# Moving the one-hot pieces and the unsplit buckets in the first edge layer of a graph network

### What does this kernel compute?

```python
def layer0(x, edge_row, edge_col, edge_vals, kernel, bias):   # edge_row = src, edge_col = dst
    h = x @ kernel                                            # 3125 x 256
    msgs = edge_vals[:, None] * h[edge_col]
    agg = jax.ops.segment_sum(msgs, edge_row, num_segments=3125)
    return jax.nn.relu(agg + bias)

x = _layernorm(x + layer0(x, src, dst, edge_weight, L0_gnn_kernel, L0_gnn_bias), axis=-1)
```

### Which lines change?

The unsplit buckets were 6 and 18 on ScalarE and 12 and 23 on VectorE; they become 4, 8, 16 and 20, all on ScalarE. VectorE's three one-hot pieces move from b = 0, 1, 3 to b = 0, 4, 8. Buckets 4, 8, 16 and 20 are those at b = 4 and b = 8 of the two halves. Two of the six normalization parts move by one bucket.

```diff
-WHOLE0 = ((6, 18), (12, 23))
+WHOLE0 = ((4, 8, 16, 20), ())
...
-        fin_at = dict(zip([6, 8, 9, 11, 14], range(fin.parts - 1))) | {18: fin.parts - 1}
+        fin_at = dict(zip([6, 7, 9, 10, 14], range(fin.parts - 1))) | {18: fin.parts - 1}
...
-                    if nxt and b in (0, 1, 3):
-                        edges_onehot(*nxt, {0: 0, 1: 1, 3: 2}[b])
+                    if nxt and b in (0, 4, 8):
+                        edges_onehot(*nxt, b // 4)
```

### Where does the old version spend its time?

The page is one execution under the profiler, slowest core; times in us unless marked ns, Lnnn a source line. Parts: engine busy times, 40 slices in busy tenths (PEclk is TensorE's granted clock), DMA queues, the critical chain, the costliest instruction groups (busy, mean ns, idle before and its releaser), DMA issues. The chain is left out here.

```text
span 1769.9 us, 43046 instructions
## 1 busy us (share of the span) xinstructions
PE 1445.2 (82%) x12379; PEld 1313.9 (74%) x12379; DVE 1348.4 (76%) x2845; ACT 945.4 (53%) x1849; POOL 539.6 (30%) x571
## 2 busy tenths in 40 slices
PE   2898779999999855999999999869999799996000
PEld 1454579999999834898889889659999699995000
DVE  5998279999999795888888888465665577777165
ACT  0222568888888643776777777534444444443000
POOL 2000200000000112887888888530000000002384
PEclk9999989999999976999999999889999899998555
DMA  2200033323333002222222222000000000002222
GB/s 65 70 0 0 12 120 107 107 107 108 107 106 109 32 0 89 95 90 94 90 93 90 92 90 82 1 1 0 0 0 0 1 0 0 0 1 53 39 68 65
DMA packets 57605, 96.67 MB, mean 55 GB/s; under 512 B 19249, under 2 KB 31809, under 8 KB 57559
## 3 DMA queue, kind: packets, MB, share of 16 engines
q1 hardware_dynamic: 52157, 92.33, 15.1%
q0 software_dynamic: 4672, 3.55, 0.9%
q10 hardware_dynamic: 729, 0.25, 0.1%
HBM read 89.25 MB, written 6.82 MB: 54 GB/s over the span
## 5 line engine op out<-in xcount | busy, mean ns | idle before, releaser
L1145 PE MATMUL sums<-hs,kept 125*125 125x260 f32 x2500 | 386.5, 296 | 0.8 <-ACT kept L1171 0.8
L1656 POOL TENSOR_TENSOR second<-message,first 128x520 fp32r<-128x520 f32 x250 | 343.4, 1389 | 130.7 <-ACT first L1819 129.2
L1145 PEld LDWEIGHTS sums<-hs,kept 125*125 125x125 f32 x2500 | 322.5, 188 | 1.1 <-issue 1.1
L1171 ACT CAST kept<-dense 125x500 fp32r<-125x500 f32 (+1 forms) x350 | 186.4, 533 | 232.0 <-PE dense L1134 232.0
L1094 DVE TENSOR_TENSOR arena<-ids,node_pairs 128x1000 bf16<-128x1000 bf16 (+1 forms) x300 | 215.4, 761 | 92.3 <-PE dense L1134 87.5
L1439 PE MATMUL edge_rows<-hs,from_target 125*128 125x256 f32 x1250 | 280.1, 306 | 0.0
L1393 ACT ACTIVATE first<-edge_rows,scale 128x256 fp32r<-128x256 f32 x525 | 237.1, 478 | 28.1 <-PE edge_rows L1439 25.2
L1725 DVE TENSOR_TENSOR message<-edge_rows,scale 128x520 f32<-128x520 f32 (+1 forms) x325 | 215.6, 673 | 44.3 <-PE edge_rows L1921 40.7
L1346 DVE SCALAR_TENSOR_TENSOR second<-edge_rows,scale,first 128x256 fp32r<-128x256 f32 x525 | 235.2, 477 | 16.6 <-ACT first L1393 15.9
L1921 PE MATMUL edge_rows<-hs,from_target 125*128 125x260 f32 x1250 | 229.4, 305 | 1.2
L1819 ACT CAST first<-message 128x520 fp32r<-128x520 f32 x250 | 156.4, 627 | 116.2 <-DVE message L1725 113.8
(11 more groups left out here) (202 smaller groups left out, 2565.7 us busy)
## 6 DMA issues: line engine op xcount, KB each, us to landing
arena<-rows_dram SPq DMA_DIRECT2D x100, 406.2 KB
arena<-rows_dram SPq DMA_DIRECT2D x100, 375.0 KB
targets_dram<-hx SPq DMA_DIRECT2D x25, 127.0 KB
x_sb<-in_x SPq DMA_DIRECT2D x1, 3125.0 KB
out_dram<-x_sb SPq DMA_DIRECT2D x5, 625.0 KB
w_sb<-in_w SPq DMA_DIRECT2D x4, 256.0 KB
sources_dram<-hl SPq DMA_DIRECT2D x25, 2.0 KB
source_l<-sources_dram,ends_l POOLq DMA_INDIRECT x25, 2.8
```

Source lines behind the costliest of these rows:

```text
L1145: last = pe.matmul(sums[slot][:, 0:FX], kept[(slot + g) % 2][:, b, :], m["hs"][:, part, i + b, :], start=i + b == 0 and part == 0, stop=i ...
L1171: act.copy(kept[(slot + g) % 2][:, 0:n, :], dense[(slot + g) % 2][:, 0:n * P].rearrange("p (b n) -> p b n", n=P)).then_inc(block_kept, 1)
L1656: pool.tensor_tensor(second[:, p, 0:wide], message[:, p, 0:wide], first[:, p, 0:wide].bitcast(F32), ALU.subtract).then_inc(seconds, 1)
```

### How long did it take before?

| what | value |
|---|---|
| median of three runs | 1776.18 us |
| profiled execution, its span | 1771.6 us, 1769.9 us |
| busy in 460 to 500 us: PE, VectorE, ScalarE | 39.10, 38.11, 34.09 us |
| granted TensorE clock there | 1.00 |
| DMA busy share there | 0.31 |
| TensorE's turn waiting for VectorE's one-hot, 240 to 500 us | 5.1 us in 17 waits |
| ScalarE waiting for gathers, 240 to 500 us | 17.9 us in 54 waits |
| ScalarE waiting for turns, 240 to 500 us | 16.8 us in 51 waits |

### Faster or slower?

The edit hardly moved the run time (+0.29%).

The changed kernel takes 1781.32 us, the median of 20 runs (1777.9 to 1784.26), against 1775.81 us for 20 runs of the kernel before. The ratio is 1.0029, with a 95% interval of 1.0022 to 1.0037: slower by 5.5 us, where 10 us less were forecast. The profiled execution has a span of 1776.3 us (1769.9 before).

What follows compares the result with a forecast made beforehand. TensorE was taken to bound the first edge layer; closing 24 holes of 0.45 us gives 10.8 us, taken as 10, for a forecast of 1766 us, range 1762 to 1774, with 0.72 for faster.

Steps and rivals of the forecast that it cites:

- The later pieces 1 and 2 are wanted only in the next half.: VectorE's one-hot pieces 1 and 2, made later in a half: claimed not needed before the next half; no size given.
- The sum: First edge layer: 24 turns to a second half's work at 0.45 us each, 10.8 us, taken as 10 us less.
- TensorE bounds the layer, with one hole of 0.45 us in each tile, and the hole is VectorE's: First edge layer, 14.93 us a tile: TensorE loses 0.45 us at the second half's first turn, waiting for VectorE's piece 0.
- Two remainders fewer in VectorE's first half: Buckets 4 and 8 leave VectorE's first half, about 0.4 us each; VectorE would reach bucket 12 near 388.6 instead of 389.40.
- with some 0.4 us to spare: Second half's first turn: piece 0 would end near 389.6, TensorE wants it at 390.10, so the hole should close.
- ScalarE has room for two more scalings a tile: Second half: two more scalings, about 0.4 to 0.5 us each, against 2 us a tile of ScalarE waiting.
- The strongest way to the other side: Second half: late ScalarE scalings delay bucket 0 and piece 0, opening a second 0.45 us hole; near 1787 us; slower 0.08.

### Why was the prediction wrong?

A tile is the work on 125 nodes and has two halves. While one half is worked on, VectorE makes three one-hot pieces for the next half out of row numbers, which two copies bring into buffers ahead of it; TensorE turns piece 0. The edges of a tile lie in 25 buckets, and b is a bucket's place in its half; for a bucket that is split, VectorE makes a remainder after ScalarE's scaling, and for one that ScalarE scales unsplit it does nothing. A hole is the time that TensorE stands idle before such a turn.

**The main cause of the slowdown is the load of the row numbers, which the later one-hot pieces push back.** The buffers of a half's pieces may be loaded again only after piece 2, their last reader. Moving piece 2 from b = 3 to b = 8 moved the end of piece 2 from 2.94 to 5.14 us after the start of piece 0, and the load takes 10.02 us from issue to the next piece 0. With 0.18 us in between that is 15.34 us, longer than the 14.93 us that a tile took, so VectorE waits about 1 us for each tile's load and TensorE 0.65 us for VectorE. With one of the two copies issued right after piece 0, which then waits for that copy alone, and all compute engines' work in the changed order, the kernel went from 0.29% slower than before to 0.69% faster (1763.82 against 1774.55 us). Making the same late load faster, by spreading it over 128 partitions, gave 1758.25 us.

The steps of the prediction, one by one:

- "The later pieces 1 and 2 are wanted only in the next half." This is the step that failed. It asked who needs the pieces, and not who waits for their inputs to be free. The sum had no term for the load; the runs put 0.65 us of new TensorE hole a tile in its place, about 16 us over 24 tiles (24 x 0.65).
- Behind it stood a DMA share of 0.31 in the page before, which the prediction did not work with at all. It is what 5 of 16 engines at full work would show: copies to 128 partitions instead of 125 raised it to 0.98 and 1.02. The load that the prediction left out took two thirds of a tile.
- TensorE bounds the layer, with one hole of 0.45 us in each tile, and the hole is VectorE's. This held for the kernel before. With the pieces put back at b = 0, 1, 3 and the buckets left at their new places, the hole went from 0.45 to 0.10 us and the kernel took 1764.69 us against 1774.55, ratio 0.9944; the forecast was 10 us less for the whole change. That these 9.9 us come so near it is in part luck, as a tile shrank by 0.31 us, which is 7.4 us over 24 tiles.
- Two remainders fewer in VectorE's first half, about 0.4 us each, close the hole "with some 0.4 us to spare". This step failed too, by a wrong count. Buckets 4 and 8 lose their remainder, but bucket 6, which was not split before, gets one. VectorE's timeline has eleven remainders in the first half before the change and ten after it (not the twelve that the prediction names). One fewer is about 0.4 us, and the spare is gone. A hole of 0.18 us stayed in the changed kernel, 4 us over 24 tiles; why 0.10 to 0.18 us and not none is open.
- ScalarE has room for two more scalings a tile. It had: its wait for gathers fell from 17.9 to 5.3 us over 260 us. The strongest way to the other side was looked for here, in a late ScalarE, and that was the wrong place: both kernels that mended the load alone left ScalarE's work as it was and were faster.

The two halves of the change do not add up: the buckets alone are worth 9.9 us less, the pieces' new places alone 0.16% more (1777.3 against 1774.55 us), together 0.29% more. With the new places alone the cycle of load and pieces is about as long as a tile, which still has its old hole (15.06 us in the mean), and VectorE waits for the load in 9 of 16 tiles, mostly by 0.34 us or less. With the buckets as well, the engines could do a tile in 14.62 to 14.66 us, as the kernels without the late load show, and the cycle of 15.34 us sets the pace instead.

### What carries over to other kernels?

When an instruction moves later, ask not only who needs its result but what its reads keep occupied: here the last reader of a buffer released a 10 us load. Add up each such cycle (reader, issue, load, reader) and compare it with the period before moving anything in it. And read a DMA share against what the copies can use: here a share that stood near 5/16 while bytes moved was all that copies to 125 partitions reached, and 128 partitions took them to three times the rate in their fastest stages. So the partition count of a copy is worth a try.

### What did the runs show of the hardware?

- Copies to 125 partitions moved some 130 GB/s in their faster stretches, at a DMA share of 0.31 to 0.34; the same copies to 128 partitions moved 394 to 405 GB/s in their fastest stages, at a share of 0.98 to 1.02. Two copies of 406 KB took 10.02 us from issue to use in the first case, and a copy of 416 KB landed in 4.0 us (median) in the second.
- In the changed kernel the rate fell to 72 GB/s for 3 us in the middle of a load (127 GB/s after it) while the share stayed at 0.32. The kernel before has such stretches too, 67 to 70 GB/s at a share of 0.29 to 0.31 from 328 to 331 us. What slows these packets was not tried.
